# A decoder block on eight cores: the second layer's bias added in two places, half 1 transposed ahead of the values, reciprocal roots earlier on POOL, the small columns on ScalarE's queue, a padded context, and ten filler transposes instead of sixteen

## The chip, the cores and the metric

The kernel runs on the 8 cores of one Trainium2 chip. Each core works on one batch entry, and the cores exchange nothing. The time is the device time of the slowest core, in microseconds (us). The engines are named PE (TensorE), DVE (VectorE), ACT (ScalarE), POOL (GpSimd) and SP (SyncE, whose queue issues the DMAs).

## The reference, cut to what matters

```python
x = x + rwkv(layernorm(x))        # mixes of each token with the one before, K, V, R projections, a scan over time, Wo
x = x + xattn(layernorm(x), ctx)  # q = x@Wq+bq; k, v from the 77 context tokens; softmax; relu(out@W1+b1)@W2+b2
x = x + ffn(layernorm(x))         # rows rounded to int8, one matmul with int8 weights, scale, bias
```

x is 8 x 512 x 512 and the context 8 x 77 x 384, all in float32. In the first layer K, V and R are 512-wide projections of three mixes of x with the shifted x; the scan keeps a running maximum and two decayed sums for each channel. In the second, the attention has 16 heads of 32 over 77 keys, and the MLP is 512 to 1024 to 512. Its second bias b2 is added to x, since h @ W2 + b2 is added to x anyway.

## The kernel before, in words

Each engine has its own program, written out by hand, and semaphores alone tie them together. What an engine does next is the next line of its program, whatever is ready.

The 512 tokens are two halves of 256 (`TT`), each of two blocks of 128 (`SUB`). The first layer runs over eight units, `n = 4 * half + d`, where d is one of four chunks of 128 channels. For each unit PE projects K, V and R (`project`, L295), DVE scans and divides (`maxima`, `key_gaps`, `recurrence`, `gated`, `invert_sum`), ACT takes exponentials, and POOL takes differences and products (`gaps` writes ea on L1124 and e2 on L1127). Before that, PE transposes the normalized x of half 0 (`mix_transposes`, L281) and makes the attention's keys from the context (`context_keys`, L303), which wait for the load of `ctx_wk`. Those columns of small parameters that are one value per channel (decay, bonus, biases, mix weights) come in one small load, `columns`.

Matrices whose products must be more exact than the fast format are split into a rounded part and a remainder. ACT rounds (`_hi`), and DVE or POOL subtracts (`_lo`): `split_weights` on POOL makes `wq_lo` (L1155), `split_hidden_weights` on POOL makes `w1_lo` (L1174, shown as `w_lo`), and `split_weights` on DVE makes `w2_lo` (L653, also shown as `w_lo`). Products of two split matrices are three matmuls (L350 to L352 for the queries, L369 to L371 for the scores, L455 to L457 for the second MLP matrix).

The second layer is written in halves as well. `transposes(h)` (L337) turns the normalized x into `xT`; ACT and DVE split it (`split_x`), and `queries(h)` multiplies. `scores(h, s)` writes the scores of one block; DVE takes the row maxima and the offsets of the exponentials (`highest`, L682 and L686), ACT exponentiates the first eight heads straight from PSUM with these offsets (L983), DVE subtracts the maxima for the other eight (`shift`). `context_values` (L311) makes the values of the attention in three parts. `hidden(h, pairs)` is the first MLP matrix, whose result ACT rectifies and rounds (`rectify`), and POOL subtracts (`split_h`, L1188); `mlp(h, s)` is the second. Between the end of the attention of half 0 and `scores(1, 1)` the programs stand so (each engine's own order):

```python
# PE:   attend(0) | hidden(0, 0..1) | scores(1, 0) | hidden(0, 2..3) | scores(1, 1) | mlp(0, 0)
# DVE:  split_o(0) | w2_lo x8 | highest(1, 0) | shift(1, 0) | ...
# POOL: w1_lo (last) | b2 onto x, 4 blocks | split_h(0, 0..3) | probabilities(1, 0)
# ACT:  attention(0) | w2_hi x8 | rectify(0, 0..1) | exponentials(1, 0) | rectify(0, 2..3)
```

`scores(1, 1)` waits for the first eight exponentials of `exponentials(1, 0)`, because it writes over the same PSUM banks.

The reciprocal roots of the layer norms (`deviations`, L1099, written `rstd`) are on POOL; DVE then normalizes (`normalize`, L574). The third layer handles its last block in parts: before its transposes (L469) PE runs `keep_clock(END_ROUNDS)`, 16 transposes of the identity whose result nobody reads (L272).

Of the kernel before, what the change touches and what calls it, by code (L numbers as in the profile page):

```python
# [11 lines left out]
F32 = mybir.dt.float32  # L12
# [11 lines left out]
M, TD = 77, 384  # L24
H = 16
# [11 lines left out]
START_ROUNDS, MIX_ROUNDS, END_ROUNDS = 0, 0, 16  # L37
# [44 lines left out]
def decoder(nc, a):  # L82
    with ExitStack() as ctx:
# [3 lines left out]
        def sem(name):  # L87
# [55 lines left out]
            [("ctx_wk", [P, ND, M + C], F32), ("wv", [P, ND, C], F32), ("bv", [P, C], F32)])  # L143
# [89 lines left out]
        def _(sp):  # L233
            for g in range(SUB):
                sp.dma_start(x[:, g], a["x"][g * P:(g + 1) * P, :]).then_inc(x_loaded[g], 16)
            sp.dma_start(columns[:], a["columns"]).then_inc(columns_loaded, 16)
# [31 lines left out]
        def _(pe):  # L268
# [30 lines left out]
            def context_keys():  # L299
                pe.wait_ge(ctx_loaded, 16)  # L300
                for d in range(NC):
                    for c in range(ND):
                        last = nc.tensor.matmul(bank_r[1][:, d * M:(d + 1) * M], ctx_wk[:, c, M + d * P:M + (d + 1) * P], ctx_wk[:, c, 0:M],  # L303
                                                start=(c == 0), stop=(c == ND - 1))
# [222 lines left out]
            scores(0, 1)  # L527
            context_values(range(1, ND))
            transposes(1)
# [25 lines left out]
        def _(dve):  # L555
# [121 lines left out]
            def highest(h, s):  # L677
# [5 lines left out]
                                        ).then_inc(smax_ready, 1)  # L683
                dve.wait_ge(smax_ready, n + 1)
# [123 lines left out]
            for g in range(SUB):  # L808
                normalize(0, g)
            dve.wait_ge(wexp_ready, 1)  # L810
            nc.vector.tensor_scalar(decay[:], wexp[:], -1.0, None, ALU.mult).then_inc(decay_ready, 1)
            nc.vector.tensor_scalar(room[:], bonus[:], -1.0, BONUS_CAP, ALU.mult, ALU.add).then_inc(decay_ready, 1)
            nc.vector.tensor_scalar(tm_less[:], tm[:, 0:R], -1.0, None, ALU.add).then_inc(decay_ready, 1)
            dve.wait_ge(init_ready, 3)
            dve.wait_ge(decay_ready, 3)
            first_difference()
            mix(0, (K, V))
# [29 lines left out]
            highest(0, 0)  # L847
            add_mixed(SUB)
# [7 lines left out]
            split_x(1)  # L856
            shift(0, 1)
# [11 lines left out]
            for s in range(SUB):  # L869
                highest(1, s)  # L870
                shift(1, s)
# [31 lines left out]
        def _(act):  # L903
# [144 lines left out]

            act.wait_ge(const_ready, 3)
            zeros = zero[:].unsqueeze(2).to_broadcast([P, NC, HM])  # L1050
            nc.scalar.activation(keys_hi[:], zeros, ACT.Copy).then_inc(hi_zeroed, 1)
            nc.scalar.activation(keys_lo[:], zeros, ACT.Copy).then_inc(lo_zeroed, 1)
            act.wait_ge(columns_loaded, 16)
            nc.scalar.activation(wexp[:], decay_log[:], ACT.Exp).then_inc(wexp_ready, 1)
            copy_transposed(0)
            weigh_difference(0)
# [37 lines left out]
        def _(pool):  # L1094
# [131 lines left out]
            for n in range(UNITS):  # L1226
# [8 lines left out]
                if n == 5:  # L1235
                    split_weights(wq_raw, wq_hi, wq_lo, wq_hi_ready, 0, range(NC), wq_ready)
                    for g in range(SUB):
                        deviations(1, g)
                if n + 1 < UNITS:
# [15 lines left out]
            for g in range(NS):  # L1255
                add_bias(g, 1, b2, biased)
            split_h(0, range(4))
# [63 lines left out]
```

## Time and profile before

| | us |
|---|---|
| median of 3 runs (lowest, highest) | 176.25 (176.16, 176.38) |
| time of the profiled execution | 175.28 |
| its span, slowest core (core 1) | 173.5 |
| its span, fastest core (core 3) | 172.0 |
| busy in the span: PE / DVE / POOL / ACT | 155.7 / 123.1 / 103.7 / 86.3 |

The span runs from the first to the last instruction of a core; the time also holds what lies around it (1.8 us here). All rows below are of core 1, the slowest, unless a group says otherwise. In a timeline row the columns are start, length (both us), engine, line, operation, what is written and read, shape, count, and in brackets the idle time before it with what ended it. A row with a count over 1 holds several instructions that follow each other; matmuls overlap, so their spacing is shorter than their length. A row's length also holds the time that an instruction stands started and blocked.

### The profile page before, as it was taken

Reading aid. Unit: us, or ns where it says so; the run is one execution under the profiler, and the core shown is the slowest. Engines: PE = TensorE matmul, PEld = TensorE weight load, DVE = VectorE, ACT = ScalarE, POOL = GpSimd, SP = SyncE. Lnnn points to the kernel's source line nnn. Section 1 sums busy time; section 2 is a strip of 40 time slices with the busy share of each in tenths; the row PEclk is TensorE's granted clock in tenths of the full one; section 3 lists DMA queues with packets and bytes.
Section 4 is the critical chain, followed back from the end, with each engine's and each line's share of the span. In section 5 each row is a group of like instructions: output and inputs, shape, how many; then the busy total and the mean of one; then the engine's idle time right before and its main releaser. Section 6 shows DMA issues by size and latency. Waiting matters only on the chain.

```text
span 173.5 us, 2685 instructions; the slowest of 8 cores (172.0 to 173.5 us)
## 1 busy us (share of the span) xinstructions
PE 155.7 (90%) x922; PEld 127.8 (74%) x922; DVE 123.1 (71%) x227; ACT 86.3 (50%) x228; POOL 103.7 (60%) x123
## 2 busy tenths in 40 slices
PE   0469999999999989999979999987999999999890
PEld 0369888887864878965649759987887599889770
DVE  1690189999995799999799849976588180037872
ACT  8154266284872072675455679539604718630120
POOL 1380676989989984867256997603644405281451
PEclk9999999999999999999999999999999999999999
DMA  6899999980000000494000200000000000003003
GB/s 138 197 304 330 337 284 307 278 281 2 0 0 4 0 0 0 135 329 140 4 0 0 62 4 0 2 0 4 0 0 0 0 4 0 0 4 121 0 0 123
DMA packets 7453, 14.72 MB, mean 85 GB/s; under 512 B 656, under 2 KB 1424, under 8 KB 7440
## 3 DMA queue, kind: packets, MB, share of 16 engines
q1 hardware_dynamic: 7440, 14.56, 27.8%
q8 instruction: 7, 0.11, 0.3%
q14 instruction: 6, 0.05, 0.1%
HBM read 13.51 MB, written 1.05 MB: 84 GB/s over the span
## 4 chain that ended last, share of the span: by engine, by line
PE 53%; DVE 25%; issue 8%; ACT 5%; DMA 5%; POOL 1%; SPq 1%; DVEq 0%; POOLq 0%; ACTq 0%
PE bank_s L295 12%; DVE w_lo L653 5%; DMA ctx_wk<-in_ctx_wk 5%; PE bank_r L326 4%; PE bank_r L457 4%; PE bank_r L455 4%; PE bank_r L456 4%; PE bank_r L303 3%; PE bank_s L391 3%; PE bank_s L382 2%; PE bank_m L417 2%; DVE smax L682 2%; PE bank_m L418 2%; PE bank_m L419 2%; DVE sums L619 2%
## 5 line engine op out<-in xcount | busy, mean ns | idle before, releaser
L295 PE MATMUL bank_s<-xm,w_mix 128*128 128x256 f32 x192 | 44.7, 394 | 0.1
L295 PEld LDWEIGHTS bank_s<-xm,w_mix 128*128 128x128 f32 x192 | 37.9, 199 | 6.3 <-issue 0.5
L1188 POOL TENSOR_TENSOR h_lo<-ht,h_hi 128x512 fp32r<-128x512 f32 x8 | 11.0, 1379 | 21.5 <-ACT h_hi L1024 21.4
L1099 POOL TENSOR_TENSOR rstd<-vareps,neghalf 128x1 f32<-128x1 f32 x12 | 7.6, 632 | 18.6 <-DVE vareps L558 15.3
L417 PE MATMUL bank_m<-oT_hi,w_hi 128*128 128x256 f32 x64 | 18.4, 287 | 0.0
L418 PE MATMUL bank_m<-oT_lo,w_hi 128*128 128x256 f32 x64 | 17.9, 280 | 0.0
L419 PE MATMUL bank_m<-oT_hi,w_lo 128*128 128x256 f32 x64 | 17.9, 280 | 0.0
L923 ACT ACTIVATE k<-bank_s 128x256 f32<-128x256 f32 x8 | 3.1, 384 | 25.5 <-DVE eb L605 25.5
L983 ACT ACTIVATE prob<-bank_s,offset 128x77 f32<-128x77 f32 x32 | 9.9, 340 | 8.1 <-DVE offset L686 8.1
L1174 POOL TENSOR_TENSOR w_lo<-w_raw,w_hi 128x512 fp32r<-128x512 f32 x8 | 11.7, 1477 | 2.0 <-ACT w_hi L946 1.3
L417 PEld LDWEIGHTS bank_m<-oT_hi,w_hi 128*128 128x128 f32 x64 | 12.0, 188 | 0.9 <-issue 0.8
L641 DVE RECIPROCAL den<-den 128x256 f32<-128x256 f32 x7 | 12.3, 1753 | 0.2
L418 PEld LDWEIGHTS bank_m<-oT_lo,w_hi 128*128 128x128 f32 x64 | 12.1, 188 | 0.0
L419 PEld LDWEIGHTS bank_m<-oT_hi,w_lo 128*128 128x128 f32 x64 | 12.0, 188 | 0.0
L455 PE MATMUL bank_r<-w_hi,h_hi 128*128 128x512 f32 (+1 forms) x32 | 11.9, 373 | 0.0
L457 PE MATMUL bank_r<-w_lo,h_hi 128*128 128x512 f32 (+1 forms) x32 | 11.8, 367 | 0.0
L456 PE MATMUL bank_r<-w_hi,h_lo 128*128 128x512 f32 (+1 forms) x32 | 11.7, 364 | 0.0
L801 DVE TENSOR_TENSOR x<-x,xn 128x512 f32<-128x512 f32 x2 | 2.3, 1186 | 11.9 <-POOL xn L1210 11.9
L996 ACT ACTIVATE probT<-bank_s 77x512 f32<-77x512 f32 x12 | 6.7, 589 | 8.1 <-PE bank_s L382 8.1
L326 PE MATMUL bank_r<-wo,rw 128*128 128x512 f32 x24 | 10.6, 592 | 0.0
L567 DVE BATCH_NORM_STATS2 stats<-x 128x6 f32<-128x512 f32 x11 | 7.6, 692 | 3.2 <-DMA x<-in_x 2.9
L1179 POOL TENSOR_TENSOR prob<-prob,sinv 128x616 f32<-128x616 f32 x4 | 6.1, 1521 | 6.3 <-DVE sinv L705 6.3
(185 smaller groups left out, 427.3 us busy)
## 6 DMA issues: line engine op xcount, KB each, us to landing
w_raw<-in_xW SPq DMA_DIRECT2D x2, 2048.0 KB, 14.6
w_mix<-in_w_mix SPq DMA_DIRECT2D x12, 256.0 KB, 9.5
x<-in_x SPq DMA_DIRECT2D x4, 256.0 KB, 6.2
wo<-in_WoT SPq DMA_DIRECT2D x1, 1024.0 KB, 12.8
wq_raw<-in_xWq SPq DMA_DIRECT2D x1, 1024.0 KB, 15.1
ctx_wk<-in_ctx_wk SPq DMA_DIRECT2D x1, 883.5 KB, 7.9
wv<-in_xWv SPq DMA_DIRECT2D x1, 768.0 KB, 15.6
out<-x SPq DMA_DIRECT2D x3, 256.0 KB, 2.1
```

What stands on the lines that cost most here:

```text
L295: last = nc.tensor.matmul(bank_unit(m, n % 2), w_mix[:, d, m, c, :], xm[:, h, m, c, :], start=(c == 0), stop=(c == NC - 1))
L326: last = nc.tensor.matmul(bank_out[h][s][:], rw[:, h, d, r], wo[:, d, :], start=(d == 0), stop=(d == NC - 1))
L417: nc.tensor.matmul(out, w1_hi[:, c, cols], oT_hi[:, c, :], start=(c == 0), stop=False)
L418: nc.tensor.matmul(out, w1_hi[:, c, cols], oT_lo[:, c, :], start=False, stop=False)
L419: last = nc.tensor.matmul(out, w1_lo[:, c, cols], oT_hi[:, c, :], start=False, stop=(c == NC - 1))
L455: nc.tensor.matmul(bank[:, cols], h_hi[:, e, r], w2_hi[:, e, cols], start=(e == 0), stop=False)
L456: nc.tensor.matmul(bank[:, cols], h_lo[:, e, r], w2_hi[:, e, cols], start=False, stop=False)
L457: last = nc.tensor.matmul(bank[:, cols], h_hi[:, e, r], w2_lo[:, e, cols], start=False, stop=(e == NF - 1))
L641: nc.vector.reciprocal(inverse(n), den[:]).then_inc(inv_ready, 1)
L983: last = nc.scalar.activation(prob[:, s, head], bank_s[:, c, col:col + M], ACT.Exp, scale=SCALE, bias=offset[:, s, head:head + 1], accum_o ...
L1174: nc.gpsimd.tensor_tensor(w1_lo[:, i, cols], w1_raw[:, i, cols], w1_hi[:, i, cols].bitcast(F32), ALU.subtract).then_inc(w1_ready, 1)
L1188: nc.gpsimd.tensor_tensor(h_lo[:, 2 * i:2 * i + 2, :], ht[:, i % H_SLOTS], h_hi[:, 2 * i:2 * i + 2, :].bitcast(F32), ALU.subtract).then_in ...
```

## The change

Seven things move; nothing is computed differently.

1. POOL adds b2 to the blocks of half 0 where it added all four, and to those of half 1 after the first two pieces of `split_h(0)`.
2. PE does `transposes(1)` before the last two parts of `context_values`.
3. `highest` is cut in two; its second part, `offsets`, stands right behind it in three of four places, and for (0, 1) behind `split_x(1)`.
4. POOL takes the roots of layer 1 for half 0 after three of the four pieces of `wq_lo`.
5. `columns` is loaded from ACT's queue, first thing, instead of SP's between x and `ctx_wk`. ACT takes the exponential of the decay after its first transposes and mixes, and DVE makes `decay` and `room` after its mixes.
6. The context is padded from 77 to 80 columns in `ctx_wk`, so that a partition's row is 7104 bytes instead of 7068.
7. 10 filler transposes instead of 16.

```diff
-START_ROUNDS, MIX_ROUNDS, END_ROUNDS = 0, 0, 16
+START_ROUNDS, MIX_ROUNDS, END_ROUNDS = 0, 0, 10
...
-            [("ctx_wk", [P, ND, M + C], F32), ...
+            [("ctx_wk", [P, ND, MP + C], F32), ...
...
-            sp.dma_start(columns[:], a["columns"]).then_inc(columns_loaded, 16)
             sp.dma_start(ctx_wk[:], a["ctx_wk"]).then_inc(ctx_loaded, 16)
...
             scores(0, 1)
+            transposes(1)
             context_values(range(1, ND))
-            transposes(1)
             queries(1)
...
+            def offsets(h, s):
+                n = SUB * h + s
                 dve.wait_ge(smax_ready, n + 1)
                 need(dve, exp_ready, n - SUB + 1)
                 nc.vector.tensor_scalar(offset[:, s, :], smax[:, s, :], -SCALE, None, ALU.mult).then_inc(offset_ready, 1)
...
             highest(0, 1)
             split_x(1)
+            offsets(0, 1)
             shift(0, 1)
...
+            act.dma_start(columns[:], a["columns"]).then_inc(columns_loaded, 16)
             act.wait_ge(const_ready, 3)
...
+            copy_transposed(0)
             act.wait_ge(columns_loaded, 16)
+            weigh_difference(0)
             nc.scalar.activation(wexp[:], decay_log[:], ACT.Exp).then_inc(wexp_ready, 1)
-            copy_transposed(0)
-            weigh_difference(0)
...
-                    split_weights(wq_raw, wq_hi, wq_lo, wq_hi_ready, 0, range(NC), wq_ready)
+                    split_weights(wq_raw, wq_hi, wq_lo, wq_hi_ready, 0, range(NC - 1), wq_ready)
                     for g in range(SUB):
                         deviations(1, g)
+                    split_weights(wq_raw, wq_hi, wq_lo, wq_hi_ready, 0, range(NC - 1, NC), wq_ready)
...
-            for g in range(NS):
+            for g in range(SUB):
                 add_bias(g, 1, b2, biased)
-            split_h(0, range(4))
+            split_h(0, range(2))
+            for g in range(SUB, NS):
+                add_bias(g, 1, b2, biased)
+            split_h(0, range(2, 4))
```

On POOL, in unit 5 of the first layer, these instructions stand in a row before (the last products of unit 4, the remainders of Wq, the two roots, then the differences of unit 6):

```order
L1144 TENSOR_TENSOR num<-num,sums 128x256
L1134 TENSOR_TENSOR kv<-eb,v 128x256
L1150 TENSOR_TENSOR rw<-num,den 128x256
L1155 TENSOR_TENSOR wq_lo<-wq_raw,wq_hi 128x512 x4
L1099 TENSOR_TENSOR rstd<-vareps,neghalf 128x1 x2
L1124 TENSOR_TENSOR ea<-pp 128x256
L1127 TENSOR_TENSOR e<-k,pp 128x256
```

After, the same place reads:

```order
L1144 TENSOR_TENSOR kv<-eb,v 128x256
L1160 TENSOR_TENSOR rw<-num,den 128x256
L1165 TENSOR_TENSOR wq_lo<-wq_raw,wq_hi 128x512 x3
L1109 TENSOR_TENSOR rstd<-vareps,neghalf 128x1 x2
L1165 TENSOR_TENSOR wq_lo<-wq_raw,wq_hi 128x512
L1134 TENSOR_TENSOR ea<-pp 128x256
L1137 TENSOR_TENSOR e<-k,pp 128x256
```

One remainder of Wq now stands between the roots and the differences of unit 6.

On PE, between the scores of block (0, 1) (L369 to L371) and the queries of half 1 (L350 on), in the difference:

```order
 L370 MATMUL bank_s<-keys_hi,q_lo 128x308
 L371 MATMUL bank_s<-keys_lo,q_hi 128x308
+L337 MATMUL bank_m<-ident,xn 128x128 x8
 L311 MATMUL bank_r<-wv,ctx_wk 77x512 x2
-L337 MATMUL bank_m<-ident,xn 128x128 x8
 L350 MATMUL bank_m<-xT_hi,wq_hi 128x256
 L351 MATMUL bank_m<-xT_lo,wq_hi 128x256
```

The eight transposes passed the two value matmuls (each of which the profile shows as two instructions).

On POOL, between the last remainders of W1 and the probabilities of half 1, before:

```order
L1179 TENSOR_TENSOR prob<-prob,sinv 128x616
L1174 TENSOR_TENSOR w_lo<-w_raw,w_hi 128x512 x2
L1197 TENSOR_TENSOR x<-x,b 128x512 x4
L1188 TENSOR_TENSOR h_lo<-ht,h_hi 128x512 x4
L1179 TENSOR_TENSOR prob<-prob,sinv 128x616 x2
```

And after:

```order
L1189 TENSOR_TENSOR prob<-prob,sinv 128x616
L1184 TENSOR_TENSOR w_lo<-w_raw,w_hi 128x512 x2
L1207 TENSOR_TENSOR x<-x,b 128x512 x2
L1198 TENSOR_TENSOR h_lo<-ht,h_hi 128x512 x2
L1207 TENSOR_TENSOR x<-x,b 128x512 x2
L1198 TENSOR_TENSOR h_lo<-ht,h_hi 128x512 x2
L1189 TENSOR_TENSOR prob<-prob,sinv 128x616 x2
```

Two of the four additions of b2 passed two remainders of h.

## Rows read from the trace of the kernel before

**Rows 1.** Timeline of PE, first 27 us.

```profile
6.60 2.01 PE L281 MATMUL bank_m<-ident,xn 128*128 128x128 f32 x8 [6.60 <-DVE xn L574]
10.05 5.40 PE L303 MATMUL bank_r<-ctx_wk 128*128 128x77 f32 x24 [1.44 <-DMA ctx_wk<-in_ctx_wk]
...
15.25 11.12 PE L295 MATMUL bank_s<-xm,w_mix 128*128 128x256 f32 x40
```

**Rows 2.** The same stretch of PE on core 3.

```profile
15.25 9.69 PE L295 MATMUL bank_s<-xm,w_mix 128*128 128x256 f32 x40
```

**Rows 3.** Timeline of SP's queue, DMA issues.

```profile
1.64 0.42 SPq L236 DMA_DIRECT2D columns<-in_columns  x1
2.10 0.43 SPq L237 DMA_DIRECT2D ctx_wk<-in_ctx_wk  x1
```

**Rows 4.** Timeline of POOL, 55 to 63 us.

```profile
55.15 4.96 POOL L1155 TENSOR_TENSOR wq_lo<-wq_raw,wq_hi 128x512 fp32r<-128x512 f32 x4
...
60.06 1.07 POOL L1099 TENSOR_TENSOR rstd<-vareps,neghalf 128x1 f32<-128x1 f32 x2
...
61.20 0.61 POOL L1124 TENSOR_TENSOR ea<-pp 128x256 f32<-128x256 f32 x1
...
62.22 0.83 POOL L1127 TENSOR_TENSOR e<-k,pp 128x256 f32<-128x256 f32 x1 [0.41 <-ACT k L923]
```

**Rows 5.** Timeline of DVE, 59 to 62 us.

```profile
59.46 0.15 DVE L558 TENSOR_SCALAR vareps<-mv 128x1 f32<-128x1 f32 x1
...
61.50 0.60 DVE L574 TENSOR_SCALAR xn<-x,mv,rstd 128x512 f32<-128x512 f32 x1
```

**Rows 6.** All waits of DVE, 60 to 80 us: total, times, longest.

```profile
DVE pp L599 <- PE bank_s L295: 0.8, 1, 0.8
```

**Rows 7.** Timeline of PE at the first scores.

```profile
76.66 0.41 PE L369 MATMUL bank_s<-keys_hi,q_hi 128*128 128x308 f32 x1 [0.36 <-DVE q_lo L673]
```

**Rows 8.** Timeline of PE, 86 to 91 us.

```profile
86.14 1.88 PE L311 MATMUL bank_r<-wv,ctx_wk 128*77 128x512 f32 x4
...
87.86 1.04 PE L337 MATMUL bank_m<-ident,xn 128*128 128x128 f32 x8
...
90.08 0.39 PE L350 MATMUL bank_m<-xT_hi,wq_hi 128*128 128x256 f32 x1 [1.18 <-DVE xT_lo L667]
```

**Rows 9.** Timeline of DVE and POOL, 86 to 90 us.

```profile
86.28 0.55 DVE L574 TENSOR_SCALAR xn<-x,mv,rstd 128x512 f32<-128x512 f32 x1 [0.67 <-POOL rstd L1099]
...
88.13 1.27 POOL L1174 TENSOR_TENSOR w_lo<-w_raw,w_hi 128x512 fp32r<-128x512 f32 x1
...
88.21 1.22 DVE L686 TENSOR_SCALAR offset<-smax 128x16 f32<-128x16 f32 x1
```

**Rows 10.** Timeline of POOL, 102 to 113 us.

```profile
102.00 5.48 POOL L1197 TENSOR_TENSOR x<-x,b 128x512 f32<-128x512 f32 x4
...
109.66 3.02 POOL L1188 TENSOR_TENSOR h_lo<-ht,h_hi 128x512 fp32r<-128x512 f32 x2 [2.19 <-ACT h_hi L1024]
```

**Rows 11.** DVE's w2_lo by tile: ns min/median/max, first and last start.

```profile
L653 DVE TENSOR_TENSOR w_lo<-w_raw,w_hi x8: 675/1162/1780, 104.7 to 113.2; 128x512 fp32r<-128x512 f32 x8
```

**Rows 12.** Timeline of DVE, the offsets of block (1, 0).

```profile
115.22 0.18 DVE L686 TENSOR_SCALAR offset<-smax 128x16 f32<-128x16 f32 x1
```

**Rows 13.** Timeline of PE, last matmul of scores(1, 0), first of scores(1, 1).

```profile
110.70 0.30 PE L371 MATMUL bank_s<-keys_lo,q_hi 128*128 128x308 f32 x1
...
118.14 0.38 PE L369 MATMUL bank_s<-keys_hi,q_hi 128*128 128x308 f32 x1 [1.50 <-ACT prob L983]
```

**Rows 14.** Timeline of PE and DVE, 165 to 168 us.

```profile
165.35 1.91 PE L272 MATMUL bank_s<-ident 128*128 128x128 f32 x16
...
165.92 0.49 DVE L760 TENSOR_SCALAR prob<-xn,qr 128x512 f32<-128x512 f32 x1
...
166.33 0.74 DVE L789 SCALAR_TENSOR_TENSOR xn<-bank_r,qs,qscale 128x512 f32<-128x512 f32 x1
...
167.51 0.42 DVE L771 TENSOR_SCALAR xqT<-bank_s 128x256 bf16<-128x256 f32 x1 [0.45 <-PE bank_s L469]
```

More of the change, by code:

```diff
@@ L24 @@
 M, TD = 77, 384
+MP = 80
 H = 16
@@ L142, in decoder @@
             nc, ctx, [("ht", [P, H_SLOTS, 2, TT], F32), ("h_hi", [P, NF, TT], F32R), ("raw8", [P, NC, C // 4], I32)],
-            [("ctx_wk", [P, ND, M + C], F32), ("wv", [P, ND, C], F32), ("bv", [P, C], F32)])
+            [("ctx_wk", [P, ND, MP + C], F32), ("wv", [P, ND, C], F32), ("bv", [P, C], F32)])
         (h_lo,), (rw,) = overlay(nc, ctx, [("h_lo", [P, NF, TT], F32R)], [("rw", [P, HALVES, NC, TT], F32)])
@@ L302, in context_keys @@
                     for c in range(ND):
-                        last = nc.tensor.matmul(bank_r[1][:, d * M:(d + 1) * M], ctx_wk[:, c, M + d * P:M + (d + 1) * P], ctx_wk[:, c, 0:M],
+                        last = nc.tensor.matmul(bank_r[1][:, d * M:(d + 1) * M], ctx_wk[:, c, MP + d * P:MP + (d + 1) * P], ctx_wk[:, c, 0:M],
                                                 start=(c == 0), stop=(c == ND - 1))
@@ L809, in _ @@
                 normalize(0, g)
+            dve.wait_ge(columns_loaded, 16)
+            nc.vector.tensor_scalar(tm_less[:], tm[:, 0:R], -1.0, None, ALU.add).then_inc(decay_ready, 1)
+            dve.wait_ge(init_ready, 3)
+            first_difference()
+            dve.wait_ge(decay_ready, 1)
+            mix(0, (K, V))
             dve.wait_ge(wexp_ready, 1)
@@ L812, in _ @@
             nc.vector.tensor_scalar(room[:], bonus[:], -1.0, BONUS_CAP, ALU.mult, ALU.add).then_inc(decay_ready, 1)
-            nc.vector.tensor_scalar(tm_less[:], tm[:, 0:R], -1.0, None, ALU.add).then_inc(decay_ready, 1)
-            dve.wait_ge(init_ready, 3)
             dve.wait_ge(decay_ready, 3)
-            first_difference()
-            mix(0, (K, V))
             maxima(0)
@@ L847, in _ @@
             highest(0, 0)
+            offsets(0, 0)
             add_mixed(SUB)
@@ L870, in _ @@
                 highest(1, s)
+                offsets(1, s)
                 shift(1, s)
@@ L1312 @@
     cores = [shared | {"in_x": np.ascontiguousarray(given["x"][b]), "in_ctx_wk": np.ascontiguousarray(
-        np.concatenate([inner(given["ctx_768"][b].T), inner(given["L0_xattn_Wk"])], axis=2))} for b in range(CORES)]
+        np.concatenate([inner(np.pad(given["ctx_768"][b].T, ((0, 0), (0, MP - M)))), inner(given["L0_xattn_Wk"])],
+                       axis=2))} for b in range(CORES)]
     nc = bacc.Bacc("TRN2", target_bir_lowering=False)
```

## The prediction

> **What bounds the kernel now.** I read PE's waits first, in the brackets of its timeline, since PE is busy for 155.7 of 173.5 us and any time it stands is time lost. Five places stand out. It waits 1.44 us for the load of the context [rows 1], 0.36 us at the first scores for DVE's q_lo [rows 7], 1.18 us before the queries of half 1 [rows 8], and 1.50 us before scores(1, 1) [rows 13]. At the end it runs fillers until DVE has rounded [rows 14]. Behind each of these places I then read the engine that is waited for.
>
> Two things in those rows set the rest. First, DVE and POOL block each other. DVE's eight w2_lo have one shape and take from 0.675 to 1.780 us, and the first starts at 104.7, inside POOL's additions of b2, 102.00 to 107.48 [rows 10, 11]. Small offsets do the same: 0.18 us with POOL idle [rows 12], 1.22 us when POOL's w1_lo runs, and they end together, at 89.43 and 89.40 [rows 9]. So such an instruction stands until POOL's running one is over, and costs up to 1.1 us more. The Trainium skill has this in SBUF — State Buffer, "Who interferes with whom": a VectorE instruction with two SBUF inputs, or one in a two-port mode, and a GpSimd instruction that reads SBUF exclude each other for a whole instruction. The trace agrees.
>
> Second, PE is slow at first. Eight transposes take 2.01 us at 6.60 and 1.04 us at 87.86 [rows 1, 8], half the pace, the 1.2 GHz level, though the profile's granted clock reads 1.00 there. The forty matmuls from 15.25 take 11.12 us on core 1 and 9.69 on core 3, from the same start [rows 1, 2]: the step to 2.4 GHz comes at a different moment on each core. The slowest core is one where it comes late. That is chance, and moves a single run by up to 1.4 us.
>
> **The change part by part.**
>
> *Columns and padding (start).* SP issued columns at 1.64 and the context at 2.10 [rows 3], so the context is issued 0.46 us sooner. PE's wait of 1.44 us for it [rows 1] is the most that this can give; the least is nothing, if the bytes ahead and not the issue set the landing. I take 0.4, near the issue difference, as the row is nearest to it. The padding adds 0.5% of bytes, 0.04 us at most over a load of some 8 us; I count it in that. The Trainium skill, DMA: Bandwidth & Descriptors, "Issuing engines are not separate DMA queues", says that a second issuing engine saves only the issuing time; by it the gain would be capped at 0.46 us. ACT's exponential and DVE's decay and room (three tiny instructions) now stand in time in which both engines wait for PE's first projections, which start at 15.25 [rows 1]: nothing. Since PE runs almost without a gap from there to 60 us, the 0.4 us arrive at unit 6. **-0.4**, bounds -1.4 and 0.
>
> *Roots after three pieces.* Four wq_lo take 4.96 us, 1.24 each, and the two roots start at 60.06 [rows 4]. But the normalization that they feed starts at 61.50 with no wait in front [rows 5]: DVE is still at unit 6's scan and gap, and the roots were done at 61.13. Sooner roots give nothing. What it costs: the second variance is ready at 59.61 [rows 5], so its root ends near 60.25 (half of 1.07 us each), and the moved wq_lo runs to about 61.45. Then ea, which began at 61.20, begins at 61.45 and holds POOL until 62.05 [rows 4]. The first normalization, at 61.50, is just behind it and stands until 62.05. Before, it stood until 61.81, the end of ea, and took 0.60: +0.24. Next, POOL's e2 waits for ACT's k until 62.22 [rows 4]. Before, it came when the second normalization already ran, and stood behind it. Now the first one still runs to 62.3, so e2 is next in line and goes ahead with its 0.64 us (0.83 less the 0.19 that it stood): another +0.4 on DVE. DVE has one wait between 60 and 80 us, the one before unit 6's scan [rows 6], so what is put into its queue at 61.5 arrives at q_lo, and so at PE at 76.66 [rows 7]. **+0.65**, bounds 0 (DVE wins both turns) and +0.9.
>
> *Transposes ahead of the values.* Before, the sequence is: scores end, 1.72 us of values (86.14 to 87.86), transposes, then 2.22 us until the queries at 90.08 [rows 8], in which ACT rounds, DVE subtracts and PE stands. The normalized x was there at 86.83 [rows 9]. After: transposes 86.87 to 87.74 (eight spaced 0.108, half of the old start's pace), values 87.74 to 89.46. The remainders of xT come at 86.87 + 2.22 = 89.1 at the latest, and some 0.3 sooner as the blocked offset (88.21 to 89.43) no longer stands before them. So PE goes on at 89.5 without a wait instead of 90.08: -0.6. The offset moved behind split_x then meets the same end of POOL's piece at 89.40 and ends at 89.5, so ACT's exponentials start where they did, and attend(0), which needs their sums, has its input as PE ends its queries, at 95.1. If that chain is late by 0.2, so is PE. **-0.6**, bounds -0.7 and -0.2.
>
> *b2 in two places.* With half of the additions (2.74 of 5.48 us) POOL is done at 104.8 at the latest, and nearer 103.6 in the old times since its queue before them also shifts with the earlier work. DVE's w2_lo, from 104.67, meets none or a tail of them. The two slow ones of 1.65 and 1.78 become 0.68. Then all eight (spaced 0.60 when not blocked) are over at 109.5, before POOL's first h_lo at 109.66 [rows 10], which escapes two more blocks. So w2_lo ends 4.3 us sooner than at 113.84, and the scores of (1, 0), done on PE at 111.0 [rows 13], are what DVE waits for: maxima to 112.5. The offset comes then, while POOL does the moved additions (h_lo to 112.3, then two times 1.27), so it stands 1.1 us, like the one at 88.21 [rows 9], and ends at 113.6 instead of 115.40 [rows 12]: 1.8 us sooner. PE's wait was 1.50 [rows 13]; it vanishes whole, and PE's own matmuls are the bound. The second pair of h_lo cannot begin before ACT has done the exponentials, after 116, when the moved additions (to 114.9) are over, so they hold nothing else up. **-1.5**, bounds -1.6 and -0.4 (if the offset stands behind both additions).
>
> *Ten fillers.* Sixteen take 1.75 us from 165.35, so ten end at 166.4, just when DVE has rounded (165.92 + 0.49 = 166.41). PE's last transposes could start 0.65 sooner. But DVE is in L789 until 167.07 and takes xqT next, at 167.03 instead of 167.51 [rows 14]. **-0.45**, bounds -0.5 and -0.2.
>
> Sum: -0.4 + 0.65 - 0.6 - 1.5 - 0.45 = **-2.3 us**. On the profiled execution that is 175.28 to 173.0. The median of the runs is 0.97 us above that execution, within the chance of the pace at the start; on it, 176.25 - 2.3 = 173.95, and I say **173.9**.
>
> **The rivals.**
>
> (a) *DVE keeps its turns at 61.5.* It only needs the moved wq_lo to end 0.06 us sooner, or DVE to be served first. Against it: POOL's start at 61.45 is worked out from lengths that repeat. Time 173.3. Chance 0.2.
>
> (b) *The context lands with PE's transposes.* The load gets a cleaner path without the small packets ahead of it and with its rows padded, and the whole 1.44 us of wait go. For it: from issue at 2.10 to use at 10.05 are 7.95 us for 128 rows of 7068 bytes, 0.9 MB, which is long [rows 1, 3]. Time 172.9. Chance 0.12.
>
> (c) *The wait before scores(1, 1) stays in part.* The moved additions stand exactly where DVE wants its offset; if it stands behind both (2.5 us), the exponentials start at 115.0, 0.4 sooner than before. 176.25 - 0.4 - 0.6 - 0.4 - 0.45 + 0.65 = 175.05. For it: the blocked offsets of [rows 9]. Against it: a waiting engine gets its turn after one instruction, as the lengths never pass 1.78 us [rows 11]. Chance 0.13.
>
> (d) *Slower: columns come late from ACT's queue.* DVE's mixes now need them (tm_less) before the K mix, and PE's projections start at 15.25 [rows 1]. Each us of delay of columns past about 12 us would cost one us, and past 14.5 eats the whole 2.3. They were issued at 1.64 on SP and are now first on ACT, sooner than that; nothing speaks for it but that it is a new queue. At 16 us: 177.8. Chance 0.03.
>
> (e) *The change does nothing measurable*, losing in a place that I see nothing of what it gains: 176.2. Chance 0.04.
>
> The forecast as told has 0.48.
>
> **How the numbers follow.** 0.2% of the time, 0.35 us, is about what a measurement of this kernel can tell from no change. The forecast's own range is 173.1 to 174.7, from its bounds. Cases (a) and (b) reach down to 172.6 and (c) up to 175.3, with the 1.4 us of chance at the start damped by the median: **172.5 to 175.3**. Cases (a), (b), (c) and the forecast are all faster by over 0.2%: with half of (e) lost to either side, faster 0.91, same 0.05, slower 0.04.
>
> **What would show it.** After: L303 starts near 9.7 instead of 10.05. The first xn of layer 1 takes over 0.8 us, and PE waits over 0.36 us longer at the first scores in step with the rest. L350 of half 1 has no wait. The eight w2_lo all take about 0.68 us, the offset of (1, 0) about 1.2, and PE's 1.50 us before scores(1, 1) is gone. L771 follows L789 at once. The prediction is wrong if the wait at scores(1, 1) stays above 0.5 us, if w2_lo is still blocked, or if the gap at the queries only moves to attend(0).

## The result, and the profile after

| | before | after |
|---|---|---|
| median (lowest, highest), us | 176.2 (175.01, 176.38), 4 runs | 173.5 (173.35, 190.59), 4 runs |
| profiled execution, us | 175.28 | 173.36 |
| span of its slowest core, us | 173.5 | 171.6 (core 0) |

The ratio after to before is 0.988, 95% interval 0.984 to 0.993: faster by 2.1 us, with 1.3 and 2.9 as its ends. The run of 190.59 us, two of whose cores had a granted clock of 0.84, is left out of the ratio, and in the first eleven experiments the mean granted clock of a core was 0.94 to 0.98 where it is 0.99 here, so that all their times, those of the kernel before too, are 2 to 4% longer and are held only against times measured beside them.

Rows of after are of core 0, its slowest, and its lines are up to 10 higher from `offsets` on (L574 and L667 stay, L686 is now L690, L771 is L775). First the start, PE's timeline, as in [rows 1]:

```profile
6.91 2.02 PE L281 MATMUL bank_m<-ident,xn 128*128 128x128 f32 x8 [6.91 <-DVE xn L574]
9.17 5.41 PE L303 MATMUL bank_r<-ctx_wk 128*128 128x77 f32 x24 [0.24 <-DMA ctx_wk<-in_ctx_wk]
14.37 11.03 PE L295 MATMUL bank_s<-xm,w_mix 128*128 128x256 f32 x40
```

and the queues of SP and ACT at the start:

```profile
1.64 0.42 SPq L237 DMA_DIRECT2D ctx_wk<-in_ctx_wk  x1
```

```profile
0.74 0.40 ACTq L1058 DMA_DIRECT2D columns<-in_columns  x1
```

The context is issued 0.46 us sooner, and PE waits for it 0.24 us on this core, where core 1 of before waited 1.44; 0.3 us of that come from transposes that began later (6.91, not 6.60). On the median of the eight cores L303 starts at 9.37 instead of 9.86.

Next POOL and DVE at the roots, as in [rows 4, 5], and PE behind them:

```profile
59.27 1.27 POOL L1165 TENSOR_TENSOR wq_lo<-wq_raw,wq_hi 128x512 fp32r<-128x512 f32 x1
60.49 0.62 POOL L1134 TENSOR_TENSOR ea<-pp 128x256 f32<-128x256 f32 x1
61.28 0.64 POOL L1137 TENSOR_TENSOR e<-k,pp 128x256 f32<-128x256 f32 x1 [0.17 <-ACT k L932]
```

```profile
60.55 1.65 DVE L574 TENSOR_SCALAR xn<-x,mv,rstd 128x512 f32<-128x512 f32 x2
```

```profile
62.26 1.09 PE L337 MATMUL bank_r<-ident,xn 128*128 128x128 f32 x8 [1.14 <-DVE xn L574]
76.33 0.41 PE L369 MATMUL bank_s<-keys_hi,q_hi 128*128 128x308 f32 x1 [0.38 <-DVE q_lo L673]
```

ea starts 0.06 us ahead of the first normalization, and the two take 1.65 us together (0.84 and 0.88, overlapping) where they took 0.60 and 0.53. This is so on all eight cores, and PE's spacing ahead of L337 is 1.51 us instead of 0.92. The delay reaches the first scores whole: from the start of the first of these two normalizations to the first L369 it is 15.16 to 15.17 us on the eight cores of before and 15.75 to 15.78 on those of after.

The transposes and the queries, as in [rows 8, 9]:

```profile
85.97 0.55 DVE L574 TENSOR_SCALAR xn<-x,mv,rstd 128x512 f32<-128x512 f32 x1 [0.67 <-POOL rstd L1109]
86.57 1.09 PE L337 MATMUL bank_m<-ident,xn 128*128 128x128 f32 x8 [0.58 <-DVE xn L574]
87.50 1.88 PE L311 MATMUL bank_r<-wv,ctx_wk 128*77 128x512 f32 x4
88.81 0.68 PE L350 MATMUL bank_m<-xT_hi,wq_hi 128*128 128x256 f32 x1
89.16 0.17 DVE L690 TENSOR_SCALAR offset<-smax 128x16 f32<-128x16 f32 x1
89.33 0.28 PE L351 MATMUL bank_m<-xT_lo,wq_hi 128*128 128x256 f32 x1
```

The wait ahead of the queries is gone. Part of it came back as 0.58 us ahead of the transposes, where PE has nothing to do until the normalized x is there, and 0.3 us stand between L350 and L351 (0.52 apart, 0.23 before).

The b2 additions, DVE's remainders of W2, the offset of (1, 0) and PE at scores(1, 1), as in [rows 10 to 13]:

```profile
100.69 2.51 POOL L1207 TENSOR_TENSOR x<-x,b 128x512 f32<-128x512 f32 x2
108.85 2.70 POOL L1198 TENSOR_TENSOR h_lo<-ht,h_hi 128x512 fp32r<-128x512 f32 x2 [5.65 <-ACT h_hi L1033]
111.52 2.54 POOL L1207 TENSOR_TENSOR x<-x,b 128x512 f32<-128x512 f32 x2
111.78 1.05 DVE L690 TENSOR_SCALAR offset<-smax 128x16 f32<-128x16 f32 x1
```

```profile
L653 DVE TENSOR_TENSOR w_lo<-w_raw,w_hi x8: 681/684/685, 103.8 to 108.1; 128x512 fp32r<-128x512 f32 x8
```

```profile
115.62 0.28 PE L419 MATMUL bank_m<-oT_hi,w_lo 128*128 128x256 f32 x1
115.74 0.30 PE L369 MATMUL bank_s<-keys_hi,q_hi 128*128 128x308 f32 x1
```

All eight remainders take 0.68 us, the offset stands behind one addition (1.05 us) and ends at 112.83, and scores(1, 1) follows the matmul ahead of it at once: the 1.50 us are gone.

The end, as in [rows 14]:

```profile
162.95 1.25 PE L272 MATMUL bank_s<-ident 128*128 128x128 f32 x10
163.93 0.74 DVE L793 SCALAR_TENSOR_TENSOR xn<-bank_r,qs,qscale 128x512 f32<-128x512 f32 x1
164.59 0.41 DVE L775 TENSOR_SCALAR xqT<-bank_s 128x256 bf16<-128x256 f32 x1
165.72 0.38 PE L490 MATMUL bank_s<-wint,xqT 128*128 128x256 bf16 x2
```

xqT follows L793 at once. Cut at three matmuls ("scores" is the first matmul of a block's scores, and every distance is taken from start to start), the medians over eight cores are:

| us | before | after | moved | predicted |
|---|---|---|---|---|
| start to scores(0, 0) | 75.89 | 75.80 | -0.09 | +0.25 (start, roots) |
| to scores(1, 1) | 41.49 | 39.28 | -2.21 | -2.1 (transposes, b2) |
| to PE's last matmul | 50.58 | 50.09 | -0.49 | -0.45 (fillers) |
| to the end of the span | 4.74 | 5.67 | **+0.93** | 0 |

In the first line the roots' +0.60 stands against a start that is 0.71 us sooner (the first normalization begins at 60.02 instead of 60.73): 0.49 as at L303, and 0.22 more that PE gained between its first projection and there.

The last line was not foreseen. I call the time from PE's last matmul to the end of the span the tail. It is in the view of the DMAs: here 5 us round the last stores, 169 to 174 of core 1 before, then 167 to 172 of core 0 after (MB, and the packets' time as a share of 16 engines; then KB each and us to landing):

```profile
q14 instruction: 1, 0.01, 0.4%
issues: line engine op xcount, KB each, median us to landing
out<-x SPq DMA_DIRECT2D x2, 128.0 KB, 2.2
```

```profile
q14 instruction: 1, 0.01, 2.1%
...
out<-x SPq DMA_DIRECT2D x2, 128.0 KB, 2.8
```

One fetch of instructions of 8192 bytes runs beside the last two stores. Its share is 0.4% of 80 engine-us (16 engines for 5 us), 0.34 us, before, and 2.1%, 1.7 us, after. After, the last sixteen packets of the store, 46 ns each, start one by one when it ends. Over eight cores the fetch took 0.34 to 0.76 us before; after, six of eight took 1.4 to 2.1, and exactly these six have a tail of 5.5 to 6.0 us.

### The profile page after: what moved, and what is told of

Its sections match the earlier page's. It is cut to its first block, busy times and chain, and to the rows that moved or that the text cites. A ratio compares the mean times of both kernels' runs of the same rounds, so it can differ in the third digit from the quotient of the medians.

```text
span 171.6 us, 2674 instructions; the slowest of 8 cores (168.7 to 171.6 us)
## 1 busy us (share of the span) xinstructions
PE 154.9 (90%) x914; PEld 127.3 (74%) x916; DVE 118.1 (69%) x227; ACT 86.2 (50%) x228; POOL 103.2 (60%) x123
## 3 DMA queue, kind: packets, MB, share of 16 engines
HBM read 13.51 MB, written 1.05 MB: 85 GB/s over the span
## 4 chain that ended last, share of the span: by engine, by line
PE 61%; DVE 19%; issue 8%; DMA 4%; ACT 3%; POOL 1%; SPq 0%; DVEq 0%; POOLq 0%; ACTq 0%
PE bank_s L295 13%; PE bank_m L417 5%; PE bank_m L418 4%; PE bank_m L419 4%; DMA ctx_wk<-in_ctx_wk 4%; PE bank_r L326 4%; PE bank_r L455 4%; PE bank_r L456 4%; PE bank_r L457 4%; PE bank_r L303 3%; PE bank_s L391 3%; PE bank_s L382 2%; DVE sums L619 2%; DVE pp L599 2%; DVE den L627 2%
## 5 line engine op out<-in xcount | busy, mean ns | idle before, releaser
L1028 ACT ACTIVATE ht<-bank_m,columns 128x256 f32<-128x256 f32 x16 | 6.7, 472 | 6.1 <-PE bank_m L419 6.1
```

## The experiments

In the traces of the first eleven but one (columns on SP, whose profiled execution was slowed as a whole) the granted clock reads 0.81 in stretches between 15 and 96 us, and 1.00 from 96 us on: on core 0 of the roots alone, for example, it is 0.84 on the mean from 26 to 45 us and 0.81 from 51 to 58. A core is called stretched below where this falls into the part that is read. Runs of one kernel spread by 0.4 to 1.3% there, so distances and waits on cores that are not stretched carry the argument.

### One part alone, and one undone

The bias alone, on the kernel before:

```diff
-            for g in range(NS):
+            for g in range(SUB):
                 add_bias(g, 1, b2, biased)
-            split_h(0, range(4))
+            split_h(0, range(2))
+            for g in range(SUB, NS):
+                add_bias(g, 1, b2, biased)
+            split_h(0, range(2, 4))
```

> The kernel before with only the additions of b2 in two places. Theory (blocking by POOL's running instruction sets the wait before scores(1, 1)): all eight w2_lo on DVE take about 0.68 us on every core, the offset of block (1, 0) takes about 1.1 us instead of 0.18, PE's extra spacing before scores(1, 1) falls from 1.7 us to under 0.1, and the time is 1.5 us below the kernel before (174.7 against 176.2). Rival A (the wait hangs on ACT's or PE's own work, not on the blocked remainders): w2_lo gets shorter but PE's wait stays above 1 us, and the time moves by less than 0.5 us. Rival B (the offset stands behind both moved additions): it takes 2.4 us, and PE still waits about 1.1 us.

Measured 180.97 against 182.02 of before (181.17 with one execution of 862.14). DVE's remainders and PE's wait at the queries (cores 4 and 5):

```profile
L653 DVE TENSOR_TENSOR w_lo<-w_raw,w_hi x8: 679/682/684, 107.8 to 112.0; 128x512 fp32r<-128x512 f32 x8
```

```profile
92.95 0.39 PE L350 MATMUL bank_m<-xT_hi,wq_hi 128*128 128x256 f32 x1 [1.18 <-DVE xT_lo L667]
```

All eight are short on all eight cores, the offset takes 1.07 to 1.13 us, and no wait is left at scores(1, 1), while the one at the queries is as before. From scores(0, 0) to scores(1, 1) it is 39.8 and 39.9 us on cores 5 and 4, which are not stretched there, and was 41.5: the bias move gives 1.6 us by itself.

The transposes and the deferred offsets alone, on the kernel before:

```diff
+            transposes(1)
             context_values(range(1, ND))
-            transposes(1)
...
             split_x(1)
+            offsets(0, 1)
```

> The kernel before with only the transposes of half 1 ahead of the last value matmuls and the offsets of block (0, 1) behind split_x(1). Theory: the first queries of half 1 run 0.6 us sooner after the first scores; attend(0) follows 0.6 us sooner; the wait before scores(1, 1) stays at 1.7 us of extra spacing since DVE's chain there starts 0.6 us sooner as well; time 0.6 us below the kernel before (175.6). Rival (the gap only moves to attend(0), which waits for DVE's sums): the queries are sooner but the hidden matmuls are not, and the time is the same.

Measured 181.68 against 182.02. PE of core 6, then its w2_lo, of which the first is shown by itself, and that first one in the kernel before (core 1):

```profile
89.94 1.09 PE L337 MATMUL bank_m<-ident,xn 128*128 128x128 f32 x8 [0.58 <-DVE xn L574]
120.12 0.38 PE L369 MATMUL bank_s<-keys_hi,q_hi 128*128 128x308 f32 x1 [0.96 <-ACT prob L990]
```

```profile
L653 DVE TENSOR_TENSOR w_lo<-w_raw,w_hi x8: 680/914/1783, 107.1 to 114.0; 128x512 fp32r<-128x512 f32 x8
107.15 1.14 DVE L653 TENSOR_TENSOR w_lo<-w_raw,w_hi 128x512 fp32r<-128x512 f32 x1
```

```profile
104.67 1.65 DVE L653 TENSOR_TENSOR w_lo<-w_raw,w_hi 128x512 fp32r<-128x512 f32 x1
```

The 1.18 us ahead of the queries became 0.58 ahead of the transposes, and the queries' second matmul comes 13.0 us after the first scores instead of 13.65. The wait at scores(1, 1), which was expected to stay, fell from 1.50 to 0.96: w2_lo begins 0.6 us sooner after the first scores, nearly half the length of one addition of b2, and its first piece takes 1.14 us instead of 1.65. From scores(0, 0) to scores(1, 1) it is 40.4 us on cores 6 and 7, 1.1 less than before. So the two parts are not separate gains: 1.6 and 1.1 us alone, 2.2 together. Once no w2_lo is blocked, there are no such 0.5 us to win.

The roots alone on the kernel before, and undone in the kernel after:

```diff
-                    split_weights(..., range(NC), wq_ready)
+                    split_weights(..., range(NC - 1), wq_ready)
                     for g in range(SUB):
                         deviations(1, g)
+                    split_weights(..., range(NC - 1, NC), wq_ready)
```

> The kernel before with only the roots of layer 1 for half 0 after three of four pieces of wq_lo. Theory (POOL's ea and e2 go ahead of DVE's two normalizations): they take 0.84 and 0.88 us instead of 0.60 and 0.53, PE's spacing before the transposes of half 0 grows by 0.6 us, the first scores come 0.6 us later, time 176.8, 0.6 us above the kernel before. Rival (the delay is absorbed before the first scores, because PE or ACT has slack in units 6 and 7): the two normalizations are as long as told, but the time is within 0.2 us of before. Rival 2 (the sooner roots help): time below 176.0.

> The changed kernel with the roots back behind all four pieces of wq_lo, all else as changed. Theory: PE's spacing before the transposes of half 0 falls from 1.51 to 0.92 us, the first scores come 0.6 us sooner, time 0.6 us below the changed kernel (about 172.9). Rival (absorbed later): the same time as the changed kernel, 173.5. On the tail: if the long instruction fetch of about 1.7 us beside the last stores, which the changed kernel showed on six of eight cores, is tied to the shorter filler, it shows here too and the span ends 5.5 us after the last matmul; if it is chance, it does not, and the span ends 4.7 us after it.

Roots alone: 182.35 against 182.02. Undone: 179.98 against 182.02, 2.0 us less, where the kernel after, measured at another time, was 3.0 us below (179.41 against 182.44). By time alone the cost does not show, and undone the time even points the other way. (The three parts alone move the median by -1.05, -0.34 and +0.33. These have the signs of the sum's terms, but runs of one kernel differ by 0.8 to 2.3 us here, so they prove little.) The traces say why. Roots alone, core 5 and then core 6, POOL and DVE:

```profile
62.38 1.26 POOL L1155 TENSOR_TENSOR wq_lo<-wq_raw,wq_hi 128x512 fp32r<-128x512 f32 x1
63.60 0.62 POOL L1124 TENSOR_TENSOR ea<-pp 128x256 f32<-128x256 f32 x1
63.82 1.14 DVE L574 TENSOR_SCALAR xn<-x,mv,rstd 128x512 f32<-128x512 f32 x2
```

```profile
62.74 1.27 POOL L1155 TENSOR_TENSOR wq_lo<-wq_raw,wq_hi 128x512 fp32r<-128x512 f32 x1
63.97 0.62 POOL L1124 TENSOR_TENSOR ea<-pp 128x256 f32<-128x256 f32 x1
64.03 1.65 DVE L574 TENSOR_SCALAR xn<-x,mv,rstd 128x512 f32<-128x512 f32 x2
```

On core 5 ea starts 0.22 us ahead of the normalization and the pair takes 1.14 us; on core 6 it starts 0.06 us ahead and the pair takes 1.65. A shift of 0.16 us decides it. What shifts is the scan that opens unit 6. On core 6 it ends 0.36 us before the moved remainder of Wq does, so ea starts when POOL comes free. On core 0 it ends 0.58 us after it, since PE's projections come late: there ea follows the scan as in the kernel before, 0.29 us ahead of the normalization, and DVE keeps both its turns, as on cores 0 to 4. (On core 5 it ends 0.21 us before, and DVE loses 0.1.) The granted clock from 58 to 66 us is 0.82 to 0.97 on cores 0 to 4 and 1.00 on core 6. Over the eight kept traces with the roots moved, DVE loses 0.6 us on 47 of 64 cores, on all of after among them. With the roots undone all eight cores take 0.60 and 0.53. And in every kept trace but that of columns on SP, below, the first scores come 15.15 to 15.25 us after the first of these normalizations where DVE keeps its turns and 15.75 to 15.78 where it loses them. So the cost is real and is not absorbed, and rival (a) is what happens on cores where the scan comes late. The tail of the kernel with the roots undone was 5.36 us on the median, so it does not come with the roots.

### The start

```diff
-            act.dma_start(columns[:], a["columns"]).then_inc(columns_loaded, 16)
+            sp.dma_start(columns[:], a["columns"]).then_inc(columns_loaded, 16)
             sp.dma_start(ctx_wk[:], a["ctx_wk"]).then_inc(ctx_loaded, 16)
```

> The kernel after, with the load of columns back on SP's queue between x and the context; all else as after. It asks where the 1.24 us came from by which PE's wait for the context shrank. Theory 1, the issue: the context is issued 0.46 us later again, so it lands that much later; over eight cores the median start of L303 goes from 9.36 to about 9.8, and the time up by 0.4 to 0.5 us. Rival 2, the padding: the start of L303 stays near 9.4 and the time within 0.2 us. Rival 3, chance of one run: the starts of L303 spread over 9 to 10 us whatever is done, and no median moves by more than 0.2.

```diff
-MP = 80
+MP = 77
```

> The kernel after with the context's rows of 77 columns again instead of 80 (7068 bytes per partition); columns stay on ACT's queue. Theory 1, the issue alone: nothing moves, the median start of L303 stays within 0.15 us of the kernel after and the time within 0.2 us. Rival 2, the padding: the load of the context takes 0.4 us or more longer, L303 starts at 9.8 or later, and the time goes up by 0.4 us.

Columns on SP: 177.62, 178.45 and 178.97; the profiled execution, of 859.58 us, had the whole chip slowed three to five times, so its trace can't answer. No padding: 178.15 (177.72 to 178.43). Before, beside them: 180.05; the kernel after itself was not measured there. The middle one of the three is 0.3 us above no padding, less than their own spread, so the times decide nothing. Over the traces there is more: with columns on SP (before and the three first experiments on it) the median start of L303 is 9.86, 9.94, 9.91 and 9.49, mean 9.80; on ACT's queue (after and eight others) it is 9.31 to 10.08, mean 9.54, and without padding 9.53. So the issue seems to give some 0.3 us, where one kernel's median can be off by 0.5, and no effect of the padding is seen in its one trace. The Trainium skill, DMA: Bandwidth & Descriptors, "Issuing engines are not separate DMA queues", allows a second issuing engine the issuing time and no more. By that it is 0.46 us at most, and the mean difference of 0.26 agrees; the 0.49 of the first pair is above it by less than such medians scatter.

### The offset's place

```diff
-            split_x(1)
             offsets(0, 1)
+            split_x(1)
```

> The kernel after with the offset of block (0,1) ahead of the split of xT again, as before the change. Theory 1, the deferral carries most of the gain at the queries of half 1: the offset starts as POOL begins its second w_lo (87.85 in the trace of after), stands until its end (1.2 us), and each xT_lo comes 1.1 us later; PE stands about 1.5 us between its first and second matmul of the queries instead of 0.5, and the time goes up by 0.9 to 1.1 us. Rival 2: the offset matters little, as PE has the values to do in that time or the attention waits for the exponentials anyway; time within 0.3 us.

Measured 178.63 (without one run of 185.32), against 178.15 and 178.16 of the two kernels with this offset deferred. DVE and PE of core 3:

```profile
90.79 1.22 DVE L690 TENSOR_SCALAR offset<-smax 128x16 f32<-128x16 f32 x1
91.92 1.28 DVE L667 TENSOR_TENSOR xT_lo<-bank_m,xT_hi 128x512 fp32r<-128x512 f32 x2
```

```profile
92.66 0.38 PE L350 MATMUL bank_m<-xT_hi,wq_hi 128*128 128x256 f32 x1 [0.39 <-DVE xT_lo L667]
```

The offset stands until POOL is through, as theory 1 says. But PE waits ahead of the queries' first matmul and not behind it, and the second comes 13.67 us after the first scores instead of 13.00: it costs 0.65, not 0.9 to 1.1, since the values hide the rest. Scores(1, 1) come 0.6 us later as well (39.9 us after scores(0, 0) on cores 2 and 3, 39.2 to 39.3 on the same cores of the two kernels beside it). That is as much as the whole gain at this place, so the transposes ahead without the deferral give nothing. The deferral without the transposes was not run. In the kernel before, on core 1, it could have moved this:

```profile
88.56 1.08 ACT L963 ACTIVATE xT_hi<-bank_m 128x512 fp32r<-128x512 f32 x2 [4.10 <-PE bank_m L337]
89.34 1.27 DVE L667 TENSOR_TENSOR xT_lo<-bank_m,xT_hi 128x512 fp32r<-128x512 f32 x2
```

The first half of xT_hi was there at 89.1, and xT_lo began at 89.34, when the offset let it go. So an estimate from these rows is 0.3 us at most for the deferral alone; the rest takes both.

### The fillers and the tail

```diff
-START_ROUNDS, MIX_ROUNDS, END_ROUNDS = 0, 0, 10
+START_ROUNDS, MIX_ROUNDS, END_ROUNDS = 0, 0, 16
```

> The kernel after with 16 filler transposes instead of 10. Two things are asked. First the fillers: from the first scores(1,1) to PE's last matmul 50.6 us again instead of 50.1 (0.5 us lost). Second the tail: in the kernel after, six of eight cores need 5.5 to 6.0 us from PE's last matmul to the end of the span instead of 4.74, and there one instruction-fetch packet of 8192 bytes takes 1.4 to 2.1 us beside the last store. Theory 1: the slow fetch comes with the ten fillers (six instructions fewer ahead of it). Then all eight cores are back at 0.3 to 0.9 us for the packet and at 4.7 to 4.8 us of tail, and the time is that of the kernel after within 0.5 us, or even below it. Rival 2: the slow packet is chance or comes with another part of the change; then some cores keep it, and the time is 0.5 us above the kernel after.

Measured 178.16. From scores(1, 1) to the last matmul it is 50.64 us (50.01 and 50.11 in the two with ten fillers measured beside it), and the tail is 4.70. Its fetch, 173 to 178 of core 1:

```profile
q14 instruction: 1, 0.01, 0.9%
```

That is 0.7 us. No core's fetch is over 0.74. The time is that of ten fillers without padding, 178.15, but runs of either kernel differ by 0.7 to 1.3 us, so the traces have to say it: from scores(1, 1) to the end of the span it is 55.2 to 55.4 us in the five kernels with sixteen fillers and 55.1 to 55.9 in the eight with ten (medians over cores). The fillers' 0.5 us were given back in the tail.

```diff
-START_ROUNDS, MIX_ROUNDS, END_ROUNDS = 0, 0, 10
+START_ROUNDS, MIX_ROUNDS, END_ROUNDS = 6, 0, 10
```

> The kernel after with ten fillers at the end and the six others at PE's very start, where PE waits until 6.9 us for the normalized x anyway. All work behind them is as in the kernel after, and so is its time on each core; what differs is the number of PE's instructions and so where its code lies. It asks why the last instruction fetch (8192 bytes) takes 1.3 to 2.1 us on most cores with ten fillers and 0.3 to 0.9 us with sixteen. Theory 1, the place of the code: with the same count of instructions as before, the fetch is quick on all cores again, the tail is 4.7 us, and the time is 0.8 to 1.0 us below the kernel after. Rival 2, the timing at the end: the fetch meets the last stores as in the kernel after, five or six of eight cores have a tail of 5.4 to 6.0 us, and the time is that of the kernel after within 0.2 us.

Measured 179.77, beside 179.41 of the kernel after. Core 2, 173 to 178:

```profile
q14 instruction: 1, 0.01, 2.5%
...
out<-x SPq DMA_DIRECT2D x1, 128.0 KB, 3.8
```

The fetch took 2.0 us, and five of eight cores were over 0.9; the median tail was 5.72. The count of instructions is not what matters; theory 1 fell.

With ten fillers the store of the third block (256 KB) runs from 1.1 to 2.0 us after the last matmul, with sixteen from 0.55 to 1.45, since it did not move. In the next kernel that store is left out:

```diff
-            for g, n in ((0, 0), (1, 0), (2, 0), (LAST, 0), (LAST, 1)):
+            for g, n in ((0, 0), (1, 0), (LAST, 0), (LAST, 1)):
```

> The kernel after without the store of the third block of 128 tokens (256 KB, whose packets run from 1.1 to 2.0 us after PE's last matmul; with sixteen fillers they run from 0.55 to 1.45 us after it). That block of the output is left out; all arithmetic is done. The last two stores and the last instruction fetch stand at the same distance from PE's last matmul as in the kernel after (2.3 and 2.55 us). Theory 1: the fetch is slow in kernels with ten fillers because the last matmul moved 0.5 us towards this store and the store did not move. Then all eight cores have a fetch of 0.3 to 0.9 us and a tail of 4.5 to 4.8 us, and the time falls by 0.5 to 1.0 us. Rival 2: the nearness of that store has nothing to do with it; three or more cores keep a fetch over 0.9 us and a tail over 5 us, and the time stays within 0.3 us.

Measured 173.96 against 176.56 (ratio 0.988, 0.982 to 0.993), at a granted clock of 0.99 again. Cores 0 and 1, 5 us round the last stores:

```profile
q14 instruction: 1, 0.01, 2.1%
```

```profile
q14 instruction: 1, 0.01, 0.7%
```

Three cores kept a fetch over 0.9 us (1.69, 1.19, 1.12), with tails of 6.24, 5.30 and 5.09, and the ratio to before is that of the kernel after, where 0.5 to 1.0 us less were expected. The store's nearness is not the cause, or not alone. All profiles together:

| fillers | kernels | cores with a fetch over 0.9 us | cores with a tail over 5.2 us | median tail of each, us |
|---|---|---|---|---|
| 16 | before, bias, transposes, roots, sixteen again | 0 of 40 | 1 of 40 | 4.70 to 4.88 |
| 10 | after twice, six others | 38 of 64 | 35 of 64 | 4.95 to 5.72 |

(Columns on SP isn't counted, as its whole chip was slowed.) The tail goes with the end of the fetch and not with its length alone: wherever the fetch ends more than 3.45 us after the last matmul, the last sixteen packets of the store start as it ends, and the span ends 1.4 to 1.6 us later. On two cores with ten fillers the fetch took only 0.31 us but began 4.01 us after the last matmul, and the tail was 5.91. So that a late end of the fetch comes with ten fillers is shown. Why is open, and so is whether the fetch holds the packets or both wait for a third thing.

### A version meant to be better

The roots back behind all of wq_lo, and one part of the values ahead of the transposes:

```diff
             scores(0, 1)
+            context_values(range(1, 2))
             transposes(1)
-            context_values(range(1, ND))
+            context_values(range(2, ND))
```

> The kernel after with two moves: the roots behind all four wq_lo again (as before), and the values of the attention in three parts round the scores and the transposes, so that part 1 of the values stands ahead of transposes(1) and fills the 0.88 us in which PE waits for the normalized x there. Theory 1: the two normalizations take 0.60 and 0.53 us again and PE's spacing ahead of L337 is 0.92 instead of 1.51, 0.6 us won; the part of the values takes 0.85 us of the 0.88 us gap, and since PE then has 0.85 us less work ahead of the queries and waits there until the remainder of xT comes, the distance from scores(0,0) to scores(1,1) falls by at most 0.1 us, as DVE and ACT set the time of the queries. Together 0.5 to 0.7 us below the kernel after. Rival 2: the queries were not held by DVE, and the distance falls by 0.4 to 0.5 us as well; together 1.0 us below. Rival 3: the roots cost nothing in the median of unprofiled runs; together 0.1 us at most.

> The kernel after, unchanged, on the chip of the two others, for a comparison side by side. All theories: its ratio to the kernel before as in the first measurement, near 0.988; the two normalizations 0.84 and 0.88 us on most cores; the median start of L303 near 9.4 us. If the slow fetch comes with the ten fillers, four or more of eight cores show the tail above 5.2 us again; if it was chance, one or two at most.

Measured 179.79 against 179.41 of the kernel after (ratios 0.985 and 0.986, each about 0.006 either way): no gain that can be told. From scores(0, 0) to scores(1, 1) it is 39.7 us on cores 4 to 7 (39.8 in after, measured beside it), since PE then waits elsewhere (core 4):

```profile
92.58 0.38 PE L350 MATMUL bank_m<-xT_hi,wq_hi 128*128 128x256 f32 x1 [0.18 <-DVE xT_lo L668]
98.83 1.10 PE L382 MATMUL bank_s<-ident,prob 128*77 128x128 f32 x8 [0.35 <-DVE prob L716]
```

That is theory 1 for this part. The roots' 0.60 us came back on all eight cores (15.2 us from the first normalization to the first scores), but could hardly show in the time, as cores 0 to 3 of the kernel after, its two slowest among them, did not pay them in this trace. The repeat of after met its other expectations in part: the ratio is as in the first measurement, the long normalizations stand on four cores and not on most, and the median start of L303 is 9.60, not 9.4. Two cores had a tail above 5.2 us, which by its own sign would be chance; it is the count over all kernels, 35 of 64 against 1 of 40, that speaks for the fillers.

## Why the prediction came out right, and the term that was off

- *Sum.* -2.3 predicted, -2.1 by the ratio, -1.9 on the profiled executions. The forecast's case is the one that came. But one term was off by its whole size, and luck covered about a third of it: in the profiled pair the start gave 0.3 us more than its term.
- *Start, -0.4.* In this pair 0.49 us at L303 and 0.71 at the first normalization; the 0.22 between them is PE's pace at the start, which the prediction called chance. By the means over many traces the issue gives 0.3. The padding was counted at nothing, and nothing is seen of it. Rival (b), the whole wait gone, fell: the median start of L303 is 9.37 and on core 1 it is 9.82, where the transposes end near 8.9 and 8.6.
- *Roots, +0.65.* Both turns were lost, by the mechanism named, on all cores: +0.60, whole at the first scores. It stands on 0.16 us, so rival (a), at 0.2, was fairly a rival: it is seen where the scan comes late.
- *Transposes, -0.6, and b2, -1.5.* Together -2.21 for -2.1. The queries' second matmul moved by -0.65 (13.65 to 13.00 us after the first scores); the offset stood behind one addition and not two, so rival (c) fell. Two things were left out. A new wait of 0.58 us, for the normalized x, stands ahead of the transposes; it lies inside the predicted time and costs nothing more. And the terms are not independent: alone they are -1.1 and -1.6, as w2_lo meets POOL's additions at another moment.
- *Ten fillers, -0.45.* **The mis-sized term.** PE's last matmul came 0.49 sooner, as said. But the tail, which the sum took as fixed, grew by 0.93 us in this pair and by 0.2 to 1.0 in the others with ten. So the term is near 0 over all kernels (55.1 to 55.9 us from scores(1, 1) to the end of the span, for 55.2 to 55.4 with sixteen), and was +0.4 in the profiled pair. Why the tail grows is open.
- *Slower, (d).* Columns, issued at 0.74, held up nothing.
- *The range.* The bounds of the five terms add up to -4.2 and +0.1, so 173.1 to 174.7 does not follow from them as told; and the chances of the four cases that are faster add up to 0.93, not 0.91.

## What to carry to other kernels

When two engines block each other, the order of their starts within 0.1 to 0.2 us sets the price: look at what the partner runs at the very moment at which a short instruction comes due, and move the one that nobody waits for. Where a gain is made at the end of a kernel, read the last stores and whatever shares the DMA queues with them before it is counted. Do not add up gains whose blocked instructions meet the same partner: measured alone they were 1.6 and 1.1 us, together 2.2. And a distance between two matmuls, over all cores, says in one trace what times of 0.5% noise can't.

## What the runs showed of the hardware that was not expected

A fetch of 8192 bytes of instructions beside the last stores took 0.3 to 0.9 us in 40 of 40 cores with sixteen fillers, and 0.9 to 2.1 us in 38 of 64 with ten. The last packets of the store started when it ended, and the tail reached 6.2 us instead of 4.7.

And where two engines block each other, their turns alternate in the order in which the instructions start. In the kernel before, the first blocked w2_lo stood behind one of POOL's additions and took 1.65 us; the next addition, started before that w2_lo was over, stood in its turn and took 1.74 us instead of 1.28; the second w2_lo stood behind it and took 1.78.

```profile
105.73 1.74 POOL L1197 TENSOR_TENSOR x<-x,b 128x512 f32<-128x512 f32 x1
```

DVE's two normalizations, back to back, let POOL's e2 in between in the same way (at 61.28, in the rows of after), and the second took 0.88 us. The Trainium skill, SBUF — State Buffer, "Who interferes with whom", has the lock held for a whole instruction by whoever issues first; the lengths here agree.
